# Attention row maxima: from a TensorE transpose to a transposing DMA, with a reordered front

## What was changed

The maxima are accumulated with the sign turned (scale -1, minimum) straight into an f16 `mcol` that is 128 columns wide for each of two slots. A transposing DMA on the sync queue turns a slot into `mturn`, and a second DMA copies its 8 rows into `q2`. SHIFT moves into the bias of the exponential. The turns `m` leave the orders of TensorE and VectorE. In the front two of the four key copies go from ScalarE's queue to the sync queue, and the last tokens, the output weights and the two bias rows are loaded after the row of unit 1; the first unit's maxima are handled ahead of the copies to `far_d`.

```diff
-PE_ORDER = '11Vq222qVV11q2V2xV12VV22Vm11Vv11VV222v12V11zVVt12y11Vt2y12m2qV'
+PE_ORDER = '11Vq222qVV11q2V2xV12VV22V11Vv11VV222v12V11zVVt12y11Vt2y122qV'
-DVE_ORDER = 'RNqRRNqNNqGRqNRNsNRGNxNmRRRRNvNGNRvNRzRRNyRRNyGmN'
+DVE_ORDER = 'RNqRRNqNNqGRqNRNsNRGNxNRRRRNvNGNRvNRzRRNyRRNyGN'
...
-        mcol = sb("mcol", [128, 2, NT], f32)
+        mcol = sb("mcol", [128, 2, 128], f16)
+        mturn = sb("mturn", [128, 2, 128], f16)
...
-        mrow = sb("mrow", [NT, 128], f16)
...
+        def sp_maxima(sp, u):
+            a = 0 if u % 2 == 0 else 64
+            sp.wait_ge(rowmax_done, NT * (u + 1))
+            wait(sp, mrow_in, 16 * (u - 1))
+            sp.dma_start_transpose(mturn[:, u % 2:u % 2 + 1, :], mcol[:, u % 2, :]).then_inc(mturn_in, 16)
+            sp.wait_ge(mturn_in, 16 * (u + 1))
+            sp.dma_start(q2[a:a + 1, u % 4, :], mturn[0:NT, u % 2, :]).then_inc(mrow_in, 16)
...
+            sp.wait_ge(high0_done, 2)
+            for dst, src in ((k1[A, 1], hiT[Bh, 1]), (k1[Bh, 1], hiT[Bh, 1])):
+                sp.dma_start(dst, src).then_inc(k_in, 16)
...
-            for b, landed in ((1, x1_in), (2, x2_in), (3, x3_in)):
+            for b, landed in ((1, x1_in), (2, x2_in)):
                 sp.dma_start(ys[:, of(b), :], xv[:, of(b), :]).then_inc(landed, 16)
-            sp.dma_start(wos[:, :, :], wo.rearrange("(a p) n -> p a n", p=128)).then_inc(wos_in, 16)
-            sp.dma_start(fb[:, :], fbias.rearrange("(a n) -> a n", a=1).to_broadcast([128, D])).then_inc(fb_in, 16)
-            sp.dma_start(bob[:, :], bo.rearrange("(a n) -> a n", a=1).to_broadcast([128, D])).then_inc(fb_in, 16)
+            sp_maxima(sp, 0)
...
-            for dst, src in ((k1[A, 0], hiT[A, 1]), (k1[Bh, 0], hiT[A, 1]), (k1[A, 1], hiT[Bh, 1]), (k1[Bh, 1], hiT[Bh, 1])):
+            for dst, src in ((k1[A, 0], hiT[A, 1]), (k1[Bh, 0], hiT[A, 1])):
                 act.dma_start(dst, src).then_inc(k_in, 16)
...
-                nc.scalar.activation(P32[:, a % RING, :], scores(('2', a))[:, :], ACT.Exp).then_inc(exp_done, 1)
+                nc.scalar.activation(P32[:, a % RING, :], scores(('2', a))[:, :], ACT.Exp, bias=lst[:, 0, 61:62]).then_inc(exp_done, 1)
...
-                nc.tensor.transpose(aux[0:NT, 0:128], mcol[:, u % 2, :], ident).then_inc(aux_done, 1)
...
                 if tile == 0:
                     dve.wait_ge(toep_in[u % 3], 16 * (u // 3 + 1))
+                    wait(dve, mturn_in, 16 * (u - 1))
+                    dve.wait_ge(mcol_free, 1)
...
-                                               scale=1.0, scalar=-3.0e38, op0=ALU.add, op1=ALU.max,
+                                               scale=-1.0, scalar=3.0e38, op0=ALU.add, op1=ALU.min,
...
-                nc.vector.tensor_scalar(mrow[:, :], aux[0:NT, 0:128], -1.0, SHIFT, ALU.mult, ALU.add).then_inc(aux_free, 1)
...
-                    else:
-                        sp_mrow(sp, index)
+                    elif index > 0:
+                        sp_maxima(sp, index)
+                        if index == 1:
+                            sp_later(sp)
```

More of the change, by code:

```diff
@@ L47 @@
 RING = 4
-PE_ORDER = '11Vq222qVV11q2V2xV12VV22Vm11Vv11VV222v12V11zVVt12y11Vt2y12m2qV'
-PE_FIRST = {'1': 11, 'V': -11, 'q': 5, '2': 0, 'x': 0, 'm': 1, 'v': 2, 'z': 0, 't': -2, 'y': -2}
+PE_ORDER = '11Vq222qVV11q2V2xV12VV22V11Vv11VV222v12V11zVVt12y11Vt2y122qV'
+PE_FIRST = {'1': 11, 'V': -11, 'q': 5, '2': 0, 'x': 0, 'v': 2, 'z': 0, 't': -2, 'y': -2}
 ACT_ORDER = 'HqHEEqEHqHHExEHHEEEHHnvHEEvEHHEtHEHtHEHEqE'
 ACT_FIRST = {'H': -2, 'q': 5, 'E': 0, 'x': 0, 'n': 0, 'v': 2, 't': -2}
-DVE_ORDER = 'RNqRRNqNNqGRqNRNsNRGNxNmRRRRNvNGNRvNRzRRNyRRNyGmN'
-DVE_FIRST = {'R': 10, 'N': -1, 'q': 4, 'G': -3, 's': 0, 'x': 0, 'm': 1, 'v': 2, 'z': 0, 'y': -2}
+DVE_ORDER = 'RNqRRNqNNqGRqNRNsNRGNxNRRRRNvNGNRvNRzRRNyRRNyGN'
+DVE_FIRST = {'R': 10, 'N': -1, 'q': 4, 'G': -3, 's': 0, 'x': 0, 'v': 2, 'z': 0, 'y': -2}
 POOL_ORDER = 'LLLLLLLLLaLLLLLLL'
@@ L128, in turns @@
                 yield what, index
-AUX_TURNS = [turn for turn in turns(PE_ORDER, PE_FIRST) if turn[0] in 'qvtymxz']
+AUX_TURNS = [turn for turn in turns(PE_ORDER, PE_FIRST) if turn[0] in 'qvtyxz']
 AUX_TURNS += [(what, 2 * ITERS - 4 + half) for half in range(2) for what in 'ty']
@@ L239, in build @@
         toep_in, near_in = [sem(f"toep_in{i}") for i in range(3)], [sem(f"near_in{i}") for i in range(2)]
-        q_in, k_in, mrow_in = sem("q_in"), sem("k_in"), sem("mrow_in")
+        q_in, k_in, mrow_in, mturn_in, mcol_free = sem("q_in"), sem("k_in"), sem("mrow_in"), sem("mturn_in"), sem("mcol_free")
         low_in = [sem(f"low_in{i}") for i in range(2)]
@@ L305, in sp_first, with sp_later @@
             sp.wait_ge(zeroed, 12)
+        def sp_later(sp):
+            sp.dma_start(wos[:, :, :], wo.rearrange("(a p) n -> p a n", p=128)).then_inc(wos_in, 16)
+            sp.dma_start(fb[:, :], fbias.rearrange("(a n) -> a n", a=1).to_broadcast([128, D])).then_inc(fb_in, 16)
+            sp.dma_start(bob[:, :], bo.rearrange("(a n) -> a n", a=1).to_broadcast([128, D])).then_inc(fb_in, 16)
+            sp.dma_start(ys[:, of(3), :], xv[:, of(3), :]).then_inc(x3_in, 16)
         def sp_far(sp, n):
@@ L314, in pool_first @@
         def pool_first(pool):
+            nc.gpsimd.memset(mcol[:, :, :], 0.0).then_inc(mcol_free, 1)
             nc.gpsimd.memset(lst[:, 0, 60:61], EPS).then_inc(eps_ready, 1)
-            pool.wait_ge(eps_ready, 1)
+            nc.gpsimd.memset(lst[:, 0, 61:62], SHIFT).then_inc(eps_ready, 1)
+            pool.wait_ge(eps_ready, 2)
             for i in range(4):
@@ L419, in act_first @@
                                  scale=1.0 / WSCALE).then_inc(high0_done, 1)
-            act.wait_ge(eps_ready, 1)
+            act.wait_ge(eps_ready, 2)
             act.wait_ge(far_step, 3)
@@ L633, in act_exp_last @@
                     dst = P32[:, WHOLE.index(j) % RING, :]
-                nc.scalar.activation(dst, src, ACT.Exp).then_inc(exp_done, 1)
+                nc.scalar.activation(dst, src, ACT.Exp, bias=lst[:, 0, 61:62]).then_inc(exp_done, 1)
             def act_high_last(act, j):
@@ L812, in sp_result @@
                 sp.dma_start(outv[:, of(b), :], ys[:, of(b), :]).then_inc(result_out[b], 16)
[L814 to L817, removed]
             def pe_scores_free(pe, turn):
@@ L1101, in dve_values @@
                                         ALU.mult).then_inc(pv_free, 1)
-            def dve_max(dve, u):
-                dve.wait_ge(aux_done, AUX['m', u] + 1)
-                wait(dve, mrow_in, 16 * u)
-                nc.vector.tensor_scalar(mrow[:, :], aux[0:NT, 0:128], -1.0, SHIFT, ALU.mult, ALU.add).then_inc(aux_free, 1)
             def dve_qk(dve, s):
@@ L1213, in _ @@
                         pe_values(pe, index)
-                    elif what == 'm':
-                        pe_max(pe, index)
                     elif what == 'q':
@@ L1270, in _ @@
                         dve_rowmax(dve, index)
+                        if index in (24, 40):
+                            dve_sums_of(dve, index // 16 - 1)
                     elif what == 'N':
@@ L1274, in _ @@
                         dve_values(dve, index)
[L1275 to L1278, removed]
                     elif what == 'q':
```

## The program it belongs to

```python
def attn(x, Wq, Wkv, Wo, bo, rel_emb):
    q = (x @ Wq).reshape(b, n, h, d).transpose(0, 2, 1, 3)
    ...
    dots = jnp.einsum('bhid,bhjd->bhij', q, k) * scale
    dots = dots + _rel_bias(rel_emb, n)[None]
    attn = jax.nn.softmax(dots, axis=-1)
    out = jnp.einsum('bhij,bhjd->bhid', attn, v)
    out = out.transpose(0, 2, 1, 3).reshape(b, n, h * d)
    return out @ Wo + bo

x = x + layernorm(attn(layernorm(x)))
x = x + layernorm(real(ifft(fft(layernorm(x)) @ w)) + bias)
```

## Where the time went without the edit

| | |
|---|---|
| time, median of 3 runs | 1312.62 us (1311.27 to 1312.81) |
| the profiled execution: its own time | 1312.03 us |
| the profiled execution: span | 1310.2 us |
| TensorE busy | 1259.4 us (96%) |
| ScalarE busy | 1194.2 us (91%) |
| GpSimd busy | 1151.0 us (88%) |
| VectorE busy | 1140.6 us (87%) |
| mean granted TensorE clock | 0.988 |
| DMA, mean of the span | 84 GB/s |

### One profiled run, no edit

How to read it: one execution, slowest core, us unless ns; L and a number is a source line. 1 busy time by engine, 2 the same in 40 slices (tenths; PEclk the granted TensorE clock), 3 DMA queues, 4 the chain that set the end, 5 groups by cost and what they waited for, 6 DMA issues and landing times.

```text
span 1310.2 us, 42401 instructions
## 1 busy us (share of the span) xinstructions
PE 1259.4 (96%) x17494; PEld 811.3 (62%) x17494; DVE 1140.6 (87%) x2917; ACT 1194.2 (91%) x1497; POOL 1151.0 (88%) x721
## 2 busy tenths in 40 slices
PE   4799999999999999999999999999999999999996
PEld 2255666666666666666666666666666666666665
DVE  6888999989889888888889998888988988988865
ACT  5699999999999999998999999999899999999895
POOL 8399999988888999888899999998899899988893
PEclk8799999999999999999999999999999999999998
DMA  6731223332223333222333322333222343321301
GB/s 187 196 94 58 66 66 94 94 95 73 64 53 94 110 94 92 61 54 76 94 94 94 100 68 54 94 94 94 73 67 51 93 126 94 83 72 45 83 18 34
DMA packets 69793, 109.65 MB, mean 84 GB/s; under 512 B 11008, under 2 KB 33536, under 8 KB 69600
## 3 DMA queue, kind: packets, MB, share of 16 engines
q1 hardware_dynamic: 68960, 106.08, 30.2%
q10 hardware_dynamic: 640, 0.86, 0.3%
HBM read 53.06 MB, written 3.24 MB: 43 GB/s over the span
## 4 chain that ended last, share of the span: by engine, by line
PE 59%; POOL 20%; ACT 10%; issue 6%; DVE 3%; SPq 2%; DMA 1%; DVEq 0%; ACTq 0%; POOLq 0%
POOL PP L1035 18%; PE st L860 14%; PE pre L860 7%; PE pv L875 6%; PE pv L877 6%; PE pv L876 6%; PE aux L900 4%; PE st L842 4%; ACT PP L975 4%; PE aux L930 3%; ACT P L958 3%; PE pre L842 2%; ACT ys L1011 2%; PE aux L921 2%; PE aux L911 1%
## 5 line engine op out<-in xcount | busy, mean ns | idle before, releaser
L1035 POOL TENSOR_TENSOR PP<-P,PP 128x1024 f16<-128x1024 f32 x504 | 1061.0, 2137 | 122.2 <-ACT PP L975 119.3
L975 ACT ACTIVATE PP<-P 128x1024 f16<-128x1024 f32 x504 | 516.9, 1055 | 1.0
L1074 DVE CUSTOM_DVE_ANT_0 st<-st,toep 128x1024 f32<-128x1024 f32 x342 | 421.4, 1245 | 11.6 <-issue 10.0
L875 PEld LDWEIGHTS pv<-V,PP 128*128 128x128 f16 x4032 | 372.0, 99 | 87.8 <-issue 61.7
L875 PE MATMUL pv<-V,PP 128*128 128x65 f16 x4032 | 411.0, 193 | 1.4 <-POOL PP L1035 1.3
L876 PE MATMUL pv<-V,PP 128*128 128x64 f16 x4032 | 409.8, 193 | 0.0
L877 PE MATMUL pv<-V,PP 128*128 128x65 f16 x4032 | 408.7, 195 | 0.0
L876 PEld LDWEIGHTS pv<-V,PP 128*128 128x128 f16 x4032 | 373.7, 97 | 24.6
L877 PEld LDWEIGHTS pv<-V,PP 128*128 128x128 f16 x4032 | 374.0, 97 | 0.0
L958 ACT ACTIVATE P<-st 128x1024 f32<-128x1024 f32 x336 | 341.3, 1025 | 32.2 <-DVE st L1086 22.5
L860 PE MATMUL st<-q,k 128*128 128x512 f16 x1364 | 342.4, 380 | 5.7 <-ACT P L958 4.6
(11 more groups left out here) (187 smaller groups left out, 1394.6 us busy)
## 6 DMA issues: line engine op xcount, KB each, us to landing
toep<-brow_d SPq DMA_DIRECT2D x64, 480.0 KB, 4.6
q<-hiT SPq DMA_DIRECT2D x128, 128.0 KB, 2.4
k<-hiT SPq DMA_DIRECT2D x124, 128.0 KB, 2.3
near<-erow_d SPq DMA_DIRECT2D x64, 154.0 KB, 4.4
q<-loT SPq DMA_DIRECT2D x64, 128.0 KB, 2.4
k<-loT SPq DMA_DIRECT2D x64, 128.0 KB, 2.4
k<-far_d SPq DMA_DIRECT2D x62, 64.0 KB, 2.0
ys<-L_attn_x SPq DMA_DIRECT2D x7, 512.0 KB, 5.9
```

The lines of the kernel that those rows point to most:

```text
L875: nc.tensor.matmul(acc, PP[:, u % 2, j, 0, part], v[:, DH:2 * DH + 1], start=(j == 0), stop=False)
L975: nc.scalar.activation(PP[:, u % 2, j, 0, :], P32[:, a % RING, :], ACT.Copy).then_inc(ph_done, 1)
L1035: nc.gpsimd.tensor_tensor(PP[:, u % 2, j, 1, :], P32[:, a % RING, :], PP[:, u % 2, j, 0, :], ALU.subtract).then_inc(lo_done, 1)
L1074: nc.vector.tensor_tensor_reduce(out=banks[:, :], in0=banks[:, :], in1=toep[:, u % 3, 128 * tile:128 * tile + N], scale=1.0, scalar=-3.0e3 ...
```

## Forecast, written ahead of the run

The prediction took TensorE to set the pace mid-kernel. From 1312.6 us it subtracted 7 us for the transposes and 2 us for the front, giving 1303.6, predicted as 1304 us, range 1299 to 1320.

## Timing with the edit

New time over old: 1.0048, so close to no change.

The changed kernel takes 1318.56 us (median of 6 runs, 1317.91 to 1319.07) against 1312.45 us of the kernel before: 6.1 us more, a ratio of 1.0048 with a 95% interval of 1.0035 to 1.0061. It was forecast faster, at 1304 us.

A forecast was written before the change was run, and what follows sets the result against it.

The forecast's parts named there:

- Bias in the exponential and f16 accumulation keep their instructions and should cost nothing.: ScalarE's exponentials and the accumulation of the maxima: same instructions as before, so an added cost of nothing.
- TensorE sets the pace on an unbroken chain, ScalarE has some slack.: Mid-kernel: TensorE's chain is unbroken, its longest listed wait sums to 4.1 us; ScalarE, VectorE and GpSimd have some slack.
- 64 transposes at 0.11 us, 7 us, all on the path.: TensorE mid-kernel: one transpose per unit removed, 64 in all, each holding the chain 0.11 us; 7 us saved.
- The row lands in time; the transposing DMA takes 3 to 4 us and has 4.4: Before odd units' second pass: 6.5 us available, row copy 2.0, about 4.4 left for a transposing DMA of 3 to 4.
- The feared 6 us and stalls of 51 us: Odd units: a transposing DMA of 6 us would stall TensorE 1.6 us in each of 32, 51 us; about 1355 us.
- The slower outcome that the prediction allowed for: Whole kernel slower by over 0.2%, chance 0.25; strongest way: a transposing DMA of 6 us stalling TensorE in odd units.
- The front wins 2 us.: Kernel start, before the first second pass: later bulk loads and key copies from two queues give about 2 us back.

## Looking back

### Why the prediction was wrong

The main cause of the measured outcome: the change moves the constant SHIFT from a VectorE copy into the bias operand of the exponential. Each of the 504 exponentials of 128 x 1024 then takes 1115 ns instead of 1025, and ScalarE, which had little room, paces more of the kernel: its share of the chain that ended last went from 10% to 30%. Put alone into the kernel before, this operand made it 13.2 us slower (1325.61 against 1312.42 us); taken out of the changed kernel, with a plain copy in the place of the transposing DMA both times, it made that 13.3 us faster (1305.85 against 1319.18). All the rest of the change is a gain of about 6 us (1305.85 against 1312.17), so 6.9 us should be lost; 6.1 were.

- *"Bias in the exponential and f16 accumulation keep their instructions and should cost nothing."* This is the step that failed. It put a term at nothing that measured 13 us. The instruction is the same, its operands are not: a tile is read as the bias where none was before, and that is 90 ns in each. The trace of before had a price for it: two small activations of the layer norm, of the same shape, stand one after the other, and only the first (the logarithm) has a bias tile.

```profile
L1017 ACT ACTIVATE lst<-lst 128x4 f32<-128x4 f32 x24 | 6.9, 287 | 0.0
...
L1019 ACT ACTIVATE lst<-lst 128x4 f32<-128x4 f32 x24 | 4.9, 205 | 0.8
```

  They differ by 82 ns (and in their function, so the price is an estimate). Times 504 that is 41 us of work for the engine that was already 91% busy; the exponentials' own total grew from 513.5 to 558.1 us, ScalarE's busy time by 34.9 us. The Trainium skill, page "ScalarE: Activation LUTs", section "What ACT_TABLE_LOAD costs", states that each per-partition pointer operand of an activation adds about 93 ns; the 90 ns here agree.

- *TensorE sets the pace on an unbroken chain, ScalarE has some slack.* True of the 80 us that were read; over the whole span of the kernel before, 20% of the chain was GpSimd's and 10% ScalarE's. And the slack was not sized. From 125 to 1240 us ScalarE was busy for 1046.63 of 1115 us, so 68 us were left over some 29 periods (a period of two units is about 38.9 us): 2.4 us each. Sixteen exponentials of 90 ns more ask for at most 1.4 us of that. On the mean it would fit, and most of it does fit: some 37 us more of busy ScalarE (1136.8 to 1173.5 us in the changed kernel, from the first exponential to the last) became 13 us of time. It does not fit everywhere. In the period that was read in both traces, ScalarE worked without a gap over 0.1 us while it also made the layer norm and the values' copies, before the change too, and after it TensorE waited there. TensorE's waits for the exponentials from 100 to 1240 us went from 5.7 to 11.4 us, and from the first exponential to the last it idled for 29.2 us instead of 16.3 (26.2 with the bias alone; 18.9 with the bias taken out of the changed kernel). So about 10 of the 13 us are idle TensorE; the other 3 show as longer busy time of TensorE, and why stays open.

- *64 transposes at 0.11 us, 7 us, all on the path.* The direction was right, the term was too large. With the bias taken out of the changed kernel (and a plain copy for the transposing DMA) the stretch from the first exponential to the last shrank from 1217.3 us to 1213.5 with the new front and 1214.3 with the old one: 3.0 to 3.8 us. In that stretch TensorE was busy for some 6 us less (1201.0 us before, 1194.6 and 1195.0 then), nearly the 7 us, but it idled for some 2.5 to 3 us more (16.3 us before, 18.9 and 19.3 then): part of what the transposes left free was spent waiting. TensorE was not the only limit even before.

- *The row lands in time; the transposing DMA takes 3 to 4 us and has 4.4* (6.5 less 2.0 is 4.5). Right, and with more room than estimated: it landed after 2.3 us (at most 4.0), and TensorE's matmuls waited once, for 0.6 us. The feared 6 us and stalls of 51 us did not come. A plain copy in its place gave 1319.18 us against the 1318.56 us of the change, so no part of the loss that shows is the transposing DMA's. The slower outcome that the prediction allowed for was to come from there; it came from the bias.

- *The front wins 2 us.* It won about 3: the first unit's second pass started at 42.63 us instead of 45.60, and the first exponential at 44.9 instead of 48.0 (45.7 with the bias taken out). But the reason was only half seen. The new front does not just help; the chained pair of DMAs needs it. With the old front (the key copies on one queue, the bulk loads and the copies to `far_d` ahead of the first unit's maxima), the bias taken out and a plain copy for the transposing DMA, that first copy of the maxima took 5.43 us, the first second pass started at 49.88 us, and the kernel took 1313.26 us, no better than the 1312.17 us of before.

The ledger of the change, then, between the two profiled runs: -3.1 us up to the first exponential (the front), +9.1 us from there to the last one (1226.4 against 1217.3), +0.5 us after it: 6.5 us, the difference of the spans (1316.7 against 1310.2). In the +9.1 us, the two separate sizes, +13.1 us for the bias and -3.0 to -3.8 us for the maxima's new path, make 9.3 to 10.1.

### What to carry to other kernels

That the instruction stays does not make it free to move a constant into its bias: price the operand, from any row of the trace in which a similar instruction has one and its neighbour has none, and multiply by the count. Do this for the second-busiest engine as carefully as for the busiest, and compare what is added with its slack in the stretch where it is most crowded, not with its mean. When a matmul already carries an augmented row, a constant can ride in a second spare row: here that left the exponential at 1024 ns, and with the rest of the change kept, but a plain copy for the transposing DMA, the kernel was 6.3 us faster than before. With both, the spare row and the transposing DMA, it was not measured.

### What the runs showed of the hardware that was not expected

The bias tile adds 90 ns to an activation of 128 x 1024 (1025 to 1115 ns), and 82 ns separate two activations of 128 x 4 with and without one (287 and 205 ns). Activations of 128 x 128 took 483 ns with two such tiles (bias and scale) and 294 ns with none, 95 ns for each. From 4 to 1024 elements a row that is nearly the same: here it was a cost per instruction and not per element, though the two small pairs differ in function as well. A transposing DMA of 128 x 128 f16 within on-chip memory holds the sync queue for 1.1 us and lands after 2.3 us, against 0.5 and 1.8 us for a plain copy of the same 32 KB. The same plain copy took 5.4 us once, when it was issued behind the bulk loads and the copies to `far_d`.
